# Attention with every matmul tiled in four columns of 32: scores, maximum pass and masks issued as the products with V are

## The chip, the cores and the metric

The kernel runs on one core of a Trainium2 chip, as one launch. The metric is the device time of that core in microseconds, the median of three runs. A core has five engines that run their own instruction streams and meet by semaphores: TensorE (PE, with its weight loads shown apart as PEld), VectorE (DVE), ScalarE (ACT), GpSimd (POOL) and SyncE (SP), which issues most transfers.

## The reference

A layer norm without scale feeds two branches, and the output is the input plus their product. Cut to what matters here:

```python
# x: 2 x 2048 x 1024, fp32; 32 query heads, 8 key/value heads, 32 dimensions per head
xn = layernorm(x)
qkv = xn @ w_qkv.T + b_qkv          # q: 32 heads, k and v: 8 heads
q, k = rope(q), rope(k)
scores = einsum('bqhd,bkhd->bhqk', q, k) / 32
scores = where(blocksparse_causal_mask, scores, lowest)
probs = softmax(scores)             # fp32
ctx = einsum('bhqk,bkhd->bqhd', probs, v)
s = ctx @ w_dense.T + b_dense
g = silu(ffn(xn))                   # a dense layer plus a low-rank, routed term
out = x + s * g
```

The mask lets a block of 64 queries see the 16 newest blocks of keys, every eighth block beside them, and nothing later than itself.

## The kernel before

The program has four stages: the projection (`project`, to about 595 us), the routing weights of the second branch (`route`), attention (`attend`, its main loop from 687 to 2629 us) and the output with both dense products (`finish`). The change lies in `attend`.

`attend` works on 16 groups, a group being one key/value head of one of the two sequences with its four query heads. Its loop has eight rounds of two groups each. Operands are split in high and low halves of fp16 and stacked, so that one matmul over 96 rows gives a score of nearly fp32 accuracy: `q_stack` and `k_stack` have three stacked copies of 32 dimensions, and a 97th row that carries the shift of the exponential.

Four kinds of work stand on TensorE:

- **The maximum pass** (`max_bank`, matmul at line 1429). For 128 queries it computes scores with the queries as the 128 stationary columns and up to 512 keys moving, into one of three PSUM banks; masks are added by a matmul of `ident_bf` (128 stationary columns, bf16) with a mask. VectorE takes the maximum of each row of the bank (line 1325).
- **The row transposes** (`max_row`, line 1436). The maxima of 512 queries, 16 columns of fp16, are turned into a row, copied by VectorE and placed into row 97 of `q_stack` by a transfer.
- **The scores** (`scores`, line 1450). Keys are the 128 stationary columns, up to 512 queries move; masks are added in the same way. ScalarE takes the exponential into `probs`, fp32 (line 1282). One of three further banks.
- **The products with V** (`products`, line 1461) and **the column sums** (`sums`, line 1485). They have 32 stationary columns (V, or ones), and the four heads are issued as four matmuls side by side: head h writes partitions 32h to 32h + 31, with `tile_position=(0, 32h)`. Their operands are fp32, and such a matmul stands as two in the trace, one for each of its two passes. GpSimd adds up to three blocks of `probs` beforehand (lines 1240 and 1244), so that the sums read fewer columns.

The order of all this is written out by a planner in Python (`attention_order`), from estimated costs of each piece, once for one round; every engine's program is made from the same list. Blocks of products and sums stand among scores and maximum banks. A matmul's first instruction waits on the semaphore of its bank, and the last of a piece raises the one that VectorE or ScalarE waits for.

Of the kernel before, what the change touches and what calls it, by code (L numbers as in the profile page):

```python
# [13 lines left out]
P = 128  # L14
B, S, D = 2, 2048, 1024
KC = D // P
N_KV, QH, HD = 8, 4, 32
# [1013 lines left out]
def attend(nc, ctx_parts, w_out, w_hi, w_lo, q_stack, k_stack, v_slot, qk_loaded, load_group,  # L1031
# [15 lines left out]
    with ExitStack() as ctx:  # L1047
# [73 lines left out]
        def freed_by(unit):  # L1121


            adds = sums = 0
            before = unit - PROBRING
            a = 0
            for n, (_, s, c, _, (members, _, steps, direct), _) in enumerate(SUMS):
                at = first_unit(s, c)
                for j, (m, _, _) in enumerate(steps):
                    a += 1  # L1130
                    if before >= 0 and before in [at + x for x in (members[:2] if j == 0 else (m,))]:
                        adds = a
                if before >= 0 and before in [at + m for m, _, _ in direct]:
                    sums = n + 1
            return adds, sums
# [258 lines left out]
        def _(pe):  # L1394
            pe.sem_inc(values_done, VAL0)
            pe.sem_inc(summed, ONE0)
            pe.wait_ge(set_up, 5)

            def wait_max_bank(r, k):

                if isinstance(r, int):
                    if k >= MAXRING:
                        pe.wait_ge(max_read, k + 1)
                else:
                    pe.wait_ge(max_read, r * BANKS + (max(k + 1, LEAD_BANKS + MAX0) if BANKS % MAXRING else k + 1))

            def max_bank(r, k, bank, slot):

                dst = MAXB[k % MAXRING]
                wait_max_bank(r, k)  # L1410
                t = bank["t"]
                w = sum(x for _, x in bank["pieces"])
                first = True
                mms = []
                for i, h in enumerate(bank["heads"]):
                    at = i * w
                    for start, width in bank["pieces"]:
                        mms.append((dst[:, at:at + width], q_stack[slot][0:STACK, h, t * P:(t + 1) * P],
                                    k_stack[slot][0:STACK, start:start + width]))
                        at += width  # L1420
                whole = dst[:, 0:len(bank["heads"]) * w].rearrange("p (h w) -> p h w", w=w)
                if bank["mask"] == "diagonal":
                    mms.append((whole[:, :, w - P:w], ident_bf[:, :],
                                mask_q[:, :].unsqueeze(1).to_broadcast([P, len(bank["heads"]), P])))
                elif bank["mask"] == "late queries":
                    mms.append((whole[:, :, 0:BLK], ident_bf[:, :],
                                mask_late[:, :].unsqueeze(1).to_broadcast([P, QH, BLK])))
                for m, (o, a, b) in enumerate(mms):
                    last = nc.tensor.matmul(o, a, b, start=(m == 0), stop=(m == len(mms) - 1), skip_group_check=True)  # L1429
                last.then_inc(max_full, 1)  # L1430

            def max_row(r, k, n, c, slot):

                wait_max_bank(r, k)
                pe.wait_ge(shift_done, r * 2 * NCH + n + 1)
                nc.tensor.matmul(MAXB[k % MAXRING][0:QH * TILES, 0:P], shift[slot][:, c, :], ident16[:, :], start=True,
                                 stop=True).then_inc(max_full, 1)

            def scores(r, k, s, u, h):
                j, lo, n, diagonal, far = u  # L1440
                dst = SCOREB[k % SCORERING]
                pe.wait_ge(prob_done, r * QH * UNITS + max(k + 1, PROB0))
                mms = [(dst[:, 0:BLK * n], k_stack[s][:, j * P:(j + 1) * P], q_stack[s][:, h, lo * BLK:(lo + n) * BLK])]
                if diagonal:
                    mms.append((dst[:, 0:P], ident_bf[:, :], mask_k[:, :]))
                if far:
                    mms.append((dst[:, BLK * (n - far):BLK * n].rearrange("p (a w) -> p a w", w=BLK), ident_bf[:, :],
                                mask_early[:, :].unsqueeze(1).to_broadcast([P, far, BLK])))
                for m, (o, a, b) in enumerate(mms):
                    last = nc.tensor.matmul(o, a, b, start=(m == 0), stop=(m == len(mms) - 1), skip_group_check=True)  # L1450
                last.then_inc(score_full, 1)

            def products(r, unit, s, c, i, u, last_of_chunk):
# [39 lines left out]
            for kind, m in lead:  # L1493
                if kind == "bank":
                    max_bank(0, k, m, 0)
                    k += 1
                elif kind == "row":
                    max_row(0, k, n, m, 0)
                    k += 1
                    n += 1  # L1500
            with pe.Fori(0, STEPS2) as r:
# [4 lines left out]
                for o in order:  # L1506
                    if o[0] == "bank":
                        if o[1] > 0 and o[1] not in seen:

                            seen.add(o[1])  # L1510
                            pe.wait_ge(qk_loaded[o[1] % 2], LOADS * r + (LOADS if o[1] == 1 else 2 * LOADS))
                        max_bank(r, k, o[2], o[1] % 2)
                        k += 1
                    elif o[0] == "row":
                        max_row(r, k, n, o[2], o[1] % 2)
                        k += 1
                        n += 1
                    elif o[0] == "scores":
                        _, s, c, i, u, h = o
                        if i == 0 and h == 0:  # L1520
                            q = s * NCH + c

                            pe.wait_ge(row_placed[q % 2], ROW0 + PLACED * (NCH * r + q // 2 + 1))
                        scores(r, kk, s, u, h)
                        kk += 1
                    elif o[0] == "values":
                        _, s, c, i, u, last = o
                        products(r, unit, s, c, i, u, last)
                        unit += 1
                    elif o[0] == "sums":  # L1530
                        _, s, c, i, group, last = o
                        sums(r, a, s, c, i, group, last)
                        a += group[1] is not None
# [214 lines left out]
```

## Time and profile before

| what | us |
|---|---|
| median of 3 runs | 3336.67 (3331.5 to 3341.0) |
| profiled execution, span | 3337.4 |
| main loop of attention in it (687 to 2629) | 1942 |
| TensorE busy in that loop | 1760 |
| VectorE, GpSimd, ScalarE busy in it | 1396, 1373, 1083 |
| mean granted TensorE clock, whole span | 0.943 of full |

Busy times of TensorE come from modelled ends of pipelined matmuls, so starts are the safer reading: the distance from one start to the next tells what the engine spent on an instruction. The timeline prints a start, the time until the last one of the group ends, and after "x" how many stood in the row. The profiled execution's span and the median of the runs differ by less than the runs among themselves.

### The profile page before, as it was taken

The numbers are of one execution on the slowest core, as the hardware profiler recorded it, in microseconds if no ns is written. First come the engines' busy times: TensorE is split into PE (matmuls) and PEld (weight loads), VectorE is DVE, ScalarE is ACT, GpSimd is POOL, SyncE is SP. The second block draws the span as 40 slices with busy tenths as digits, with TensorE's granted clock in tenths as the row PEclk, the third lists the DMA queues.
The fourth block names the chain that finished last, engine by engine and source line by source line (L and its number), as shares of the span: only waits on it lengthen the run. The fifth ranks groups of instructions, "written<-read, shape, count | busy, mean of one in ns | idle before, by whom it ended". The sixth has DMA issues, their size and how long they took to land. (4 is left out here: it accounts for less than half of the span.)

```text
span 3337.4 us, 65182 instructions
## 1 busy us (share of the span) xinstructions
PE 3056.3 (92%) x21486; PEld 1366.1 (41%) x21486; DVE 1909.6 (57%) x3052; ACT 1298.9 (39%) x2870; POOL 1605.9 (48%) x682
## 2 busy tenths in 40 slices
PE   5999999589889889889889889999899799999999
PEld 3555555234334334334334333333333344444444
DVE  6566665577767767677677677677677311111111
ACT  3222222245556556556456456555555300000000
POOL 1222222147767767667667668678677411111111
PEclk9999999679989989889899899899999899999999
DMA  7222322222022022022022112202202323131320
GB/s 241 98 95 106 136 70 72 46 37 41 11 45 44 11 41 44 11 42 44 15 47 35 27 35 35 39 22 38 45 14 38 144 82 119 65 120 67 120 80 29
DMA packets 121603, 204.71 MB, mean 61 GB/s; under 512 B 13697, under 2 KB 87553, under 8 KB 117058
## 3 DMA queue, kind: packets, MB, share of 16 engines
q1 hardware_dynamic: 107458, 166.91, 19.5%
q10 hardware_dynamic: 13824, 33.56, 2.8%
q8 instruction: 197, 3.23, 0.4%
q14 instruction: 124, 1.02, 0.1%
HBM read 123.08 MB, written 77.07 MB: 60 GB/s over the span
## 5 line engine op out<-in xcount | busy, mean ns | idle before, releaser
L1325 DVE TENSOR_REDUCE partial<-bank 128x1 f32<-128x512 f32 (+4 forms) x1810 | 1117.9, 664 | 462.4 <-PE bank L1429 455.4
L1282 ACT ACTIVATE probs<-bank 128x512 f32<-128x512 f32 (+6 forms) x2368 | 1004.5, 487 | 849.2 <-PE bank L1450 838.5
L1240 POOL TENSOR_TENSOR added<-probs 128x2048 f32<-128x2048 f32 (+1 forms) x192 | 651.7, 3394 | 527.4 <-PE bank L1485 274.2
L1450 PE MATMUL bank<-q_stack,k_stack 97*128 97x512 f16 (+6 forms) x2368 | 683.8, 339 | 27.5 <-issue 21.7
L1429 PE MATMUL bank<-k_stack,q_stack 96*128 96x512 f16 (+4 forms) x2623 | 635.3, 326 | 51.0 <-DVE partial L1325 43.4
L1461 PE MATMUL bank<-probs,v_slot 128*32 128x512 f32 (+6 forms) x4736 | 519.1, 512 | 0.9
L1244 POOL TENSOR_TENSOR added<-added,probs 128x2048 f32<-128x2048 f32 (+1 forms) x144 | 495.1, 3438 | 20.6 <-ACT probs L1282 10.0
L1450 PEld LDWEIGHTS bank<-q_stack,k_stack 97*128 97x128 f16 x2368 | 219.3, 100 | 537.6 <-ACT probs L1282 246.4
L1645 DVE SCALAR_TENSOR_TENSOR dense<-bank,bias 128x512 f32<-128x512 f32 x64 | 44.3, 692 | 609.6 <-PE bank L1683 609.6
L1606 POOL TENSOR_TENSOR result<-gated,xres 128x512 f32<-128x512 f32 x64 | 80.7, 1262 | 617.9 <-DVE gated L1652 617.9
L588 POOL TENSOR_TENSOR rotated<-by_cos,by_sin 128x512 f32<-128x512 f32 x80 | 136.7, 1709 | 458.0 <-DVE by_sin L798 458.0
L1669 PE MATMUL bank<-w_hi,xt 128*128 128x512 f16 x1024 | 317.4, 381 | 21.4 <-DMA xt<-xt_parts 18.8
L1429 PEld LDWEIGHTS bank<-k_stack,q_stack 96*128 96x128 f16 x2623 | 209.8, 101 | 262.3 <-DVE partial L1325 98.0
L1683 PE MATMUL bank<-w_hi,ct 128*128 128x512 f16 x1024 | 314.2, 379 | 0.0
L1628 ACT ACTIVATE gate<-bank 128x512 f32<-128x512 f32 x64 | 38.2, 597 | 598.8 <-PE bank L1672 598.8
L873 PE MATMUL bank<-xt_hi,w_hi 128*128 128x512 f16 x640 | 243.5, 380 | 6.1 <-DVE natural_z L779 6.1
L873 PE MATMUL bank<-xt_lo,w_hi 128*128 128x512 f16 x640 | 243.3, 380 | 0.0
L873 PE MATMUL bank<-xt_hi,w_lo 128*128 128x512 f16 x640 | 243.3, 380 | 0.0
L1429 PE MATMUL bank<-mask_q,ident_bf 128*128 128x128 bf16 (+2 forms) x890 | 220.8, 248 | 0.0
L1450 PE MATMUL bank<-mask_k,ident_bf 128*128 128x128 bf16 x1024 | 216.8, 228 | 0.0
L1669 PE MATMUL bank<-w_lo,xt 128*128 128x512 f16 x512 | 195.1, 381 | 0.0
L1683 PE MATMUL bank<-w_lo,ct 128*128 128x512 f16 x512 | 193.9, 379 | 0.0
(142 smaller groups left out, 3134.8 us busy)
## 6 DMA issues: line engine op xcount, KB each, us to landing
q_stack<-q_parts SPq DMA_DIRECT2D x102, 256.0 KB, 8.9
xin<-x ACTq DMA_DIRECT2D x32, 512.0 KB, 6.5
xt<-xt_parts SPq DMA_DIRECT2D x16, 1024.0 KB, 7.3
ct<-ctx_parts SPq DMA_DIRECT2D x16, 1024.0 KB, 12.2
xres<-x SPq DMA_DIRECT2D x8, 2048.0 KB, 15.8
out<-result ACTq DMA_DIRECT2D x64, 256.0 KB, 2.0
xt_parts<-xt_hi SPq DMA_DIRECT2D x8, 1024.0 KB, 7.6
xt_parts<-xt_lo SPq DMA_DIRECT2D x8, 1024.0 KB, 11.0
```

Of the source, the lines that this page charges most:

```text
L588: nc.gpsimd.tensor_tensor(rotated[f % 2][:, :], by_cos[f % 2][:, :], by_sin[f % 2][:, :], ALU.add).then_inc(rotated_done, 1)
L873: mm = nc.tensor.matmul(dst[:, 0:width], stay, move, start=(k == 0 and m == 0), stop=(k == KC - 1 and m == 2))
L1240: nc.gpsimd.tensor_tensor(dst, of(members[0]), of(m), ALU.add).then_inc(units_added, 1)
L1244: nc.gpsimd.tensor_tensor(dst, dst, of(m), ALU.add).then_inc(units_added, 1)
L1282: nc.scalar.activation(probs[prob_slot(unit)][:, h, 0:BLK * n], SCOREB[k % SCORERING][:, 0:BLK * n], ACT.Exp, scale=SM_SCALE).then_inc(pro ...
L1325: nc.vector.tensor_reduce(dst, src, AX.X, ALU.max).then_inc(max_read, 1)
L1429: last = nc.tensor.matmul(o, a, b, start=(m == 0), stop=(m == len(mms) - 1), skip_group_check=True)
L1450: last = nc.tensor.matmul(o, a, b, start=(m == 0), stop=(m == len(mms) - 1), skip_group_check=True)
L1461: last = nc.tensor.matmul(CTXB[h * HD:(h + 1) * HD, at:at + BLK * n], v_slot[s][:, j, :], probs[prob_slot(unit)][:, h, 0:BLK * n], start=( ...
L1606: nc.gpsimd.tensor_tensor(result[n % 2][:, :], gated[n % 2][:, :], xres[s][:, t, half * PSUM_BANK:(half + 1) * PSUM_BANK], ALU.add).then_i ...
L1669: nc.tensor.matmul(GATEB[n % 4][:, :], xt[s][part][:, k, toks], w[:, KC + k, cols], start=(k == 0 and m == 0), stop=False)
L1683: last = nc.tensor.matmul(DENSEB[n % 4][:, :], ct[s][part][:, k, toks], w[:, k, cols], start=(k == 0 and m == 0), stop=(k == KC - 1 and m ...
```

## The change

The matmuls at lines 1429 and 1450, each with 128 stationary columns, become four with 32, made by a new helper. Part j takes columns 32j to 32j + 31 of the stationary operand, the whole moving operand, and writes partitions 32j to 32j + 31 of the same bank. The semaphore is raised by the last of the four, as it was by the one before. The row transposes, the products and the sums are not touched.

```diff
+            def by_columns(o, stay, move, start, stop):
+
+                for j in range(P // HD):
+                    part = slice(j * HD, (j + 1) * HD)
+                    mm = nc.tensor.matmul(o[part], stay[:, part], move, start=start, stop=stop,
+                                          skip_group_check=True, tile_position=(0, j * HD))
+                return mm
+
...
                 for m, (o, a, b) in enumerate(mms):
-                    last = nc.tensor.matmul(o, a, b, start=(m == 0), stop=(m == len(mms) - 1), skip_group_check=True)
+                    last = by_columns(o, a, b, m == 0, m == len(mms) - 1)
                 last.then_inc(max_full, 1)
...
                 for m, (o, a, b) in enumerate(mms):
-                    last = nc.tensor.matmul(o, a, b, start=(m == 0), stop=(m == len(mms) - 1), skip_group_check=True)
+                    last = by_columns(o, a, b, m == 0, m == len(mms) - 1)
                 last.then_inc(score_full, 1)
```

TensorE's program in the loop, before, where scores are followed by column sums and products (a row names the output's partitions and columns):

```order
L1450 MATMUL bank<-q_stack,k_stack 128x128
L1450 MATMUL bank<-mask_k,ident_bf 128x128
L1485 MATMUL bank<-added,ones 32x512 x4
L1461 MATMUL bank<-probs,v_slot 32x128 x4
L1429 MATMUL bank<-k_stack,q_stack 128x512
L1429 MATMUL bank<-k_stack,q_stack 128x256 x2
L1429 MATMUL bank<-mask_q,ident_bf 128x2x128
L1485 MATMUL bank<-probs,ones 32x64 x4
```

The same place in the changed program:

```order
L1403 MATMUL bank<-q_stack,k_stack 32x128 x4
L1403 MATMUL bank<-mask_k,ident_bf 32x128 x4
L1493 MATMUL bank<-added,ones 32x512 x4
L1469 MATMUL bank<-probs,v_slot 32x128 x4
L1403 MATMUL bank<-k_stack,q_stack 32x512 x4
L1403 MATMUL bank<-k_stack,q_stack 32x256 x8
L1403 MATMUL bank<-mask_q,ident_bf 32x2x128 x4
L1493 MATMUL bank<-probs,ones 32x64 x4
```

Each full-width matmul has become four (all at the helper's line, 1403), the order of the pieces is the same, and every matmul in these rows now has 32 output partitions. The programs of the other engines hold the same instructions in the same order.

## Rows read from the trace of the kernel before

**Rows 1.** The page, part 1: busy us, share of the span, instructions.

```profile
PE 3056.3 (92%) x21486; PEld 1366.1 (41%) x21486; DVE 1909.6 (57%) x3052; ACT 1298.9 (39%) x2870; POOL 1605.9 (48%) x682
```

**Rows 2.** Stretches: attention's loop, busy us of each engine, granted clock, DMA.

```profile
687.00:2629.00 1942.00, 1760.19 (x15094) 731.60 (x15093) 1395.74 (x2162) 1083.33 (x2511) 1372.71 (x525) 0.93 0.18 33
```

**Rows 3.** Waits of the whole span: us in total, times, longest us.

```profile
ACT probs L1282 <- PE bank L1450: 838.5, 744, 35.1
DVE partial L1325 <- PE bank L1429: 455.4, 523, 9.5
...
PE bank L1436 <- DVE shift L1333: 59.5, 16, 7.0
...
PE bank L1436 <- DVE partial L1325: 37.5, 18, 3.2
```

**Rows 4.** TensorE's matmuls in order of time, third round: start us, us, instruction, count.

```profile
1260.25 0.22 PE L1450 MATMUL bank<-q_stack,k_stack 97*128 97x128 f16 x1
1260.31 0.22 PE L1450 MATMUL bank<-mask_k,ident_bf 128*128 128x128 bf16 x1
1260.46 1.06 PE L1485 MATMUL bank<-added,ones 128*32 128x512 f32 x8
1261.34 0.40 PE L1461 MATMUL bank<-probs,v_slot 128*32 128x128 f32 x8
1261.67 0.61 PE L1429 MATMUL bank<-k_stack,q_stack 96*128 96x512 f16 x3
...
1262.32 0.32 PE L1485 MATMUL bank<-probs,ones 128*32 128x64 f32 x8
1262.58 0.39 PE L1450 MATMUL bank<-q_stack,k_stack 97*128 97x512 f16 x1
```

**Rows 5.** The same, first and last of the third round's 32-column visits.

```profile
1183.00 1.08 PE L1461 MATMUL bank<-probs,v_slot 128*32 128x512 f32 x4
...
1417.73 0.40 PE L1485 MATMUL bank<-probs,ones 128*32 128x128 f32 x8
```

**Rows 6.** The same, a row transpose and the products behind it.

```profile
1315.73 0.22 PE L1436 MATMUL bank<-ident,shift 128*16 128x128 f16 x1
1315.74 1.07 PE L1461 MATMUL bank<-probs,v_slot 128*32 128x512 f32 x8
```

**Rows 7.** The same, in the projection: fp32 matmuls of full width, and others.

```profile
79.35 0.60 PE L818 MATMUL bank<-ident,xin 128*128 128x128 f32 x4
79.88 1.06 PE L842 MATMUL bank<-ident,natural_z 128*32 128x128 f32 x8
...
97.83 1.05 PE L849 MATMUL bank<-lim_t,z_step 32*128 32x8 f32 x8
98.81 0.39 PE L873 MATMUL bank<-xt_hi,w_hi 128*128 128x512 f16 x1
```

**Rows 8.** The same, third round: 64-wide sums with the products right behind.

```profile
1375.18 0.32 PE L1485 MATMUL bank<-probs,ones 128*32 128x64 f32 x8
1375.32 0.40 PE L1461 MATMUL bank<-probs,v_slot 128*32 128x128 f32 x8
```

**Rows 9.** The same, third round: eight 64-wide pieces of full width.

```profile
1231.99 0.40 PE L1429 MATMUL bank<-k_stack,q_stack 96*128 96x64 f16 x8
1232.22 0.28 PE L1429 MATMUL bank<-mask_late,ident_bf 128*128 128x256 bf16 x1
```

**Rows 10.** Instructions by form in attention's loop: count, busy us, mean ns, idle before.

```profile
L1429 PE MATMUL bank<-k_stack,q_stack 96*128 96x512 f16 x1411 | 497.6, 401 | 42.6 <-DVE partial L1325 42.1 <-issue 0.3
L1450 PE MATMUL bank<-q_stack,k_stack 97*128 97x512 f16 x1216 | 414.8, 394 | 27.5 <-issue 21.7 <-ACT probs L1282 3.6
...
L1450 PE MATMUL bank<-mask_k,ident_bf 128*128 128x128 bf16 x1024 | 216.8, 228 | 0.0
L1429 PE MATMUL bank<-mask_q,ident_bf 128*128 128x128 bf16 x768 | 177.6, 231 | 0.0
...
L1450 PE MATMUL bank<-mask_early,ident_bf 128*128 128x64 bf16 x384 | 67.4, 205 | 0.0
...
L1429 PE MATMUL bank<-k_stack,q_stack 96*128 96x64 f16 x768 | 44.4, 194 | 0.0
```

## The prediction

> **What bounds the kernel now.** I read the page first, for the share of each engine, then the stretches, the waits, and last TensorE's instructions in order of time. The page has TensorE busy for 92% of the span and no other engine above 57% [rows 1]. The diff touches the attention stage alone; its eight rounds stand from 687 to 2629 us, and there TensorE is busy 1760 of 1942 us, VectorE 1396, GpSimd 1373, ScalarE 1083 [rows 2]. The waits say who is late: ScalarE's exponentials idle 838.5 us for scores and VectorE's maxima 455.4 us for score banks, while TensorE's own wait for VectorE before the row transposes is 59.5 us in 16 waits [rows 3]. So TensorE's stream of instructions sets the length of this stage, and what is taken out of that stream is mostly taken out of the time.
>
> In order of time the stream shows something that no instruction is charged with [rows 4]. A 128-wide score and its mask follow each other after 0.06 us (1260.25 to 1260.31). The same mask, followed by the column sums, which have 32 stationary columns, takes 0.15 us (1260.31 to 1260.46): 0.09 more. The sums' eight records (four matmuls in two passes each, issued side by side) last 0.88 us, where two passes of 1024 cycles at 2.4 GHz make 0.85: 0.02 to 0.03 for the first weights. The 128-wide products with V then take 0.33 us until the next full-width matmul (1261.34 to 1261.67), where their two passes make 0.21: 0.12 more. At 1262.32 the 64-wide sums take 0.26, which is 0.11 of streaming and 0.14 to 0.15 of the same extras. So whatever the width, a visit to the 32-column matmuls costs 0.09 going in, 0.02 for the first weights and 0.12 coming out: 0.23 us.
>
> Is it the number of columns, or the change between fp16 and fp32? Two places separate these. The row transpose has 16 columns in fp16, and the fp32 products start 0.01 us behind it [rows 6]. And in the projection four full-width fp32 matmuls of 128 columns take 0.53 us up to a 32-column one (79.35 to 79.88), so 0.11 each once 0.09 for going in is taken off [rows 7]; their two passes alone make 0.107. It is the columns. If all matmuls of the stage have 32, the extras have no cause left.
>
> **The change, part by part.** *Removed: the visits.* In the third round I count 90 visits, the first beginning at 1183.00 and the last one's final matmuls standing at 1417.73 [rows 5]. 8 rounds x 90 x 0.23 us = 166 us. Eight visits a round go to or from a row transpose, and most of these lie in waits for VectorE that stay [rows 3]: I count them at nothing, which leaves 8 x 82 x 0.23 = 151 us.
>
> *Added: three more matmuls and three more weight loads for each of those at lines 1429 and 1450.* Those with 512 moving columns are 1411 and 1216, the 128-wide masks 1024 and 768, the 64-wide pieces 768 and 384 [rows 10]. What four fp16 matmuls side by side cost, this trace does not show; it shows fp32 ones. Four of them take as long as one full-width matmul: a 128-wide pass of the products is 0.107 us by the working above, a full-width fp32 matmul 0.11 [rows 4, 7]. Taken over, a set of four with 512 columns costs what one matmul costs now, 0.216 us, and nothing is added. The other end is four in a row, 0.86 us. I take the first, since the nearest row has four streams at once.
>
> The weight loads must then hide behind the set before. The narrowest sets shown are the 64-wide sums at 1375.18: their eight matmuls and eight loads take 0.14 us until the products start, without leaving the tiling, of which the first set is some 0.08 and the second 0.055 [rows 8]. So four loads and four matmuls fit into 0.055 us, and a 128-wide mask, which streams for 0.053 and has a pitch of 0.06 now, loses nothing. A 64-wide set streams for 0.027; eight full-width ones take 0.23 us now, 0.029 each [rows 9]. With four loads it is between 0.029 and 0.055: 0 to 1152 x 0.026 = 30 us for those of rows 10. I take 0.036, 8 us, nearer to the streaming time because the 0.055 of rows 8 is itself all streaming.
>
> *Moved: nothing.* The stream has the same groups in the same order on all engines, and the semaphore steps stay on the last of four. No transfer, wait or buffer is added; other queues see only that TensorE comes sooner.
>
> *What is late next.* With 151 us less the stage is 1791 us, of which VectorE is busy 78% and GpSimd 77% by their sums above; neither becomes the bound of the stage. But TensorE already waits 59.5 + 37.5 us for VectorE before row transposes [rows 3], at points where it then arrives sooner. I give back a fifth of the gain there and to short stretches in which GpSimd's additions are the slowest: 151 - 30 = 121 us. Less the 8 us of narrow sets: 113 us.
>
> *Sum.* The profiled execution has a span of 3337.4 us, and the median of three runs, 3336.7, is the same within the 0.3% that a measurement of this kernel can tell. 3337 - 113 = 3224; I say 3222. Its own range: 3171 if all 166 us are realised and the loads hide, 3270 if a third is given back (101 us left) and the narrow sets cost their 30.
>
> **Rivals.**
> 1. *The narrow weight loads become the bound, and the kernel is slower.* The trace has one row for loads that do not hide: line 849, 128 fp32 columns against 8 moving ones, eight in 0.98 us, 0.12 each [rows 7]. If four 32-column loads one after another cost as much as one such load, every set that streams for less is paced by 0.12: 1792 masks x (0.12 - 0.06) = 108 us and 1152 narrow pieces x (0.12 - 0.029) = 105 us, 213 us in all against 121 of gain: 3337 + 92 = 3429. It decides from about 0.09 us a set on. Against it: the 0.055 of rows 8 with four loads in it. 8%. The Trainium skill speaks for this rival: TensorEngine Tiling (Array Packing), Restrictions, says that column tiling turns the fast weight load off, and TensorE: Matmul & The Clock Gate, LDWEIGHTS, gives a load's time as its columns divided by 1.2, so that four of 32 columns in a row are 107 ns (an estimate from that page). By it the sum would be some 190 us of loss against the same gain; the trace's 0.055 us for four loads says that they do not stand in a row.
> 2. *Four fp16 streams do not fit at full speed.* fp32 moves one column in two cycles, fp16 in one, so rows 4 do not prove it. At half speed the 2627 matmuls of 512 columns alone lose 2627 x 0.216 = 567 us: 3337 + 567 - 121 = 3780. For it: only that no row shows fp16 in four. Against it: bytes per cycle are the same. 4%. The Trainium skill, TensorE: Matmul & The Clock Gate, Measured speedup against the span model, has three column tiles of 512 at 2.38 times rather than 3; no run here shows that, and by it a set of four would cost about a quarter more, some 140 us on the 512-wide ones, which alone undoes the gain.
> 3. *TensorE cannot be fed fast enough.* The matmuls shown in rows 10 become 16,700 more, with as many loads, beside 15,094 in the stage [rows 2]. The fastest rate that a row shows with loads is 16 matmuls and loads in 0.14 us, 9 ns each [rows 8]; a set of eight would need 0.07. That puts 0.041 on 1152 narrow pieces and 0.01 on 1792 masks: 65 us. 121 - 65 = 56: 3281. For it: the score pieces come in bursts behind semaphores, and the engine has four times as many instructions to get through for the same columns. Against it: over the whole stage 24 ns per instruction remain. 12%.
> 4. *The freed time is waited away* at the row transposes and GpSimd's additions, because TensorE's lead is bounded by three banks either way: within 10 us of now, 3337. Against it: the 838.5 and 455.4 us for which the others wait [rows 3]. 4%.
>
> **How the numbers follow.** Forecast 72%, rivals 1 to 4 at 8, 4, 12 and 4%. Faster by over 0.3% is the forecast and rival 3, 84%; the same 4%; slower 12%. The range runs from 3170 to 3310: it holds the forecast's own range, rival 3, and leaves out the two slow ones and part of the fourth.
>
> **What would show it.** In the profile after: full-width forms gone from the stage, four times as many matmuls at the changed line; the step from products to scores as long as the products stream, without 0.12, and masks followed by sums after 0.06 rather than 0.15; sets of 512 columns 0.216 us apart. The stage takes about 1830 us in place of 1942, ScalarE's wait for scores falls by some 100 us, VectorE's wait for banks likewise, and TensorE's wait before row transposes grows. Wrong if 512-wide sets stand clearly more than 0.22 us apart (rival 2), if masks do at 0.07 or 0.12 (rivals 3, 1), or if the steps in and out remain.

## The result: 0.9% slower, and the profile after

| | before | after |
|---|---|---|
| median, us | 3334.86 (4 runs, 3331.5 to 3341.0) | 3365.73 (4 runs, 3361.6 to 3370.4) |
| after / before | | 1.0088, 95% interval 1.0073 to 1.0104 |
| span of the profiled execution, us | 3337.4 | 3366.5 |
| mean granted clock over the span | 0.943 | 0.934 |

The forecast was 3222 with a range of 3170 to 3310. The time is outside it, on the other side of the time before.

The page of the kernel after begins as below; it answers to [rows 1]. Behind the shares of the engines stands a line of its third part (queue and kind: packets, MB, share of 16 DMA engines).

```profile
PE 2935.6 (87%) x44220; PEld 1565.0 (46%) x44220; DVE 1865.9 (55%) x3052; ACT 1299.4 (39%) x2870; POOL 1612.9 (48%) x682
...
q8 instruction: 368, 6.03, 0.8%
```

TensorE has twice the instructions and 121 us *less* busy time (3056.3 before). So the engine does its work faster, and the kernel takes longer. The same line of the page of the kernel before:

```profile
q8 instruction: 197, 3.23, 0.4%
```

This queue carries instructions. A packet is 3.23 MB / 197 = 16 KB, and the 2.80 MB that came on top, divided by 2 x 22,734 more matmuls and weight loads, are 62 bytes an instruction. In the following this is read as TensorE's instruction stream, and a packet as a chunk of it; the places of the pauses below bear that out.

The stretch of attention's loop, which answers to [rows 2] (span, busy us of PE, PEld, DVE, ACT and POOL, granted clock, DMA share, GB/s):

```profile
687.00:2651.00 1964.00, 1639.45 (x37616) 931.10 (x37608) 1355.00 (x2166) 1083.90 (x2511) 1379.47 (x525) 0.92 0.18 34
```

It is 22 us longer than the 1942 of before, though TensorE is busy 121 us less in it. Its instructions at a place like that of [rows 4] (start us, us, instruction, count; a row may hold several sets of four):

```profile
1517.79 0.39 PE L1403 MATMUL bank<-k_stack,q_stack 96*32 96x512 f16 x4
1518.00 0.23 PE L1403 MATMUL bank<-q_stack,k_stack 97*32 97x128 f16 x4
1518.06 0.23 PE L1403 MATMUL bank<-mask_k,ident_bf 128*32 128x128 bf16 x4
1518.12 1.03 PE L1493 MATMUL bank<-added,ones 128*32 128x512 f32 x8
1518.97 0.39 PE L1469 MATMUL bank<-probs,v_slot 128*32 128x128 f32 x8
1519.19 0.61 PE L1403 MATMUL bank<-k_stack,q_stack 96*32 96x512 f16 x12
1519.63 0.28 PE L1403 MATMUL bank<-mask_q,ident_bf 128*32 128x256 bf16 x4
1519.74 0.28 PE L1493 MATMUL bank<-probs,ones 128*32 128x64 f32 x8
1519.85 0.39 PE L1403 MATMUL bank<-q_stack,k_stack 97*32 97x512 f16 x4
1520.07 0.39 PE L1403 MATMUL bank<-mask_early,ident_bf 128*32 128x512 bf16 x4
```

Read the steps between the starts. Mask to sums: 0.06 us, where it was 0.15. Sums to products: 0.85, the bare streaming. Products to the maximum pass: 0.22, where it was 0.33. The 64-wide sums take 0.11, where they took 0.26. A set of four of 128 columns takes 0.06 and one of 512 takes 0.21 to 0.22 (first and last steps), as one full-width matmul did. Every extra that the prediction charged to a visit is gone and none has come instead. The loss is not in these rows. It is in the waits of the whole span (us in total, times, longest), beside [rows 3]:

```profile
ACT probs L1282 <- PE bank L1403: 848.4, 745, 35.2
DVE partial L1325 <- PE bank L1403: 522.3, 501, 9.0
...
PE bank L1403 <- issue: 167.0, 60, 9.5
...
PE bank L1444 <- DVE shift L1333: 65.9, 16, 7.5
...
PE bank L1444 <- DVE partial L1325: 18.6, 10, 3.6
```

The third line is the one that has grown: 167.0 us in which TensorE waits for nothing that the profile shows, neither a semaphore nor a buffer (an unexplained wait, in what follows). Before, the line of that kind was 7 waits, one at each return of the loop:

```profile
PE bank L1450 <- issue: 21.7, 7, 3.4
```

One of the 60 in order of time, in the fourth round:

```profile
1439.58 0.24 PE L1403 MATMUL bank<-q_stack,k_stack 97*32 97x128 f16 x4
1439.64 0.23 PE L1403 MATMUL bank<-mask_k,ident_bf 128*32 128x128 bf16 x3
1447.21 0.29 PE L1403 MATMUL bank<-mask_k,ident_bf 128*32 128x128 bf16 x1 [7.34 <-issue]
1447.32 0.62 PE L1403 MATMUL bank<-k_stack,q_stack 96*32 96x512 f16 x4
```

TensorE stops *inside* a set of four: three matmuls of a mask are issued and the fourth comes 7.3 us later. No semaphore stands between the four of a set, so it is the instruction itself that isn't there. What SyncE had issued just before (start us, us of issuing, transfer, count):

```profile
1434.60 2.83 SPq L372 DMA_DIRECT2D q_stack<-q_parts  x6
1437.63 1.29 SPq L376 DMA_DIRECT2D k_stack<-k_parts  x3
1439.10 0.35 SPq L377 DMA_DIRECT2D v_slot<-v_parts  x1
1439.75 0.35 SPq L1146 DMA_DIRECT2D wst<-w_out  x1
```

These are the ten transfers that bring the next group's q, k and v, and a weight block behind them. What the 16 DMA engines did during the pause, 1439.7 to 1447.2 us (packets, MB, share of 16 engines):

```profile
q1 hardware_dynamic: 260, 0.87, 101.2%
q8 instruction: 1, 0.02, 1.5%
```

All 16 engines are full of the loads, and one chunk of instructions comes through among them. It is recorded from 1443.92 us on for 1.75 us, and TensorE goes on 1.5 us behind its end.

The other pauses show the same in the trace. The loop has 32 unexplained waits of 2 us and more, the 7 returns among them, and each of them ends 1.2 to 1.8 us behind the end of a chunk. Their places fit as well: of the 41 unexplained waits of over 1 us, any two that follow each other without a return at either one lie a whole multiple of 256 matmuls and weight loads apart, in all 26 cases. A chunk of 16 KB divided by 256 is 64 bytes, beside the 62 an instruction above. So TensorE stops where one chunk ends, and goes on when the next one has come.

In the loop the kernel after fetches this many chunks, some 40 in each of the eight rounds:

```profile
q8 instruction: 319, 5.23, 1.2%
```

and the kernel before, some 19 a round, beside the same 60.84 MB of other transfers:

```profile
q8 instruction: 150, 2.46, 0.5%
```

### The profile page after: what moved, and what is told of

It is laid out like the page before. It is cut to its first block and busy times, and to the rows that moved or that the text cites. A ratio compares the mean times of both kernels' runs of the same rounds, so it can differ in the third digit from the quotient of the medians.

```text
span 3366.5 us, 110650 instructions
## 1 busy us (share of the span) xinstructions
PE 2935.6 (87%) x44220; PEld 1565.0 (46%) x44220; DVE 1865.9 (55%) x3052; ACT 1299.4 (39%) x2870; POOL 1612.9 (48%) x682
## 5 line engine op out<-in xcount | busy, mean ns | idle before, releaser
L1403 PE MATMUL bank<-q_stack,k_stack 97*32 97x512 f16 (+6 forms) x9472 | 742.2, 341 | 128.1 <-issue 119.7
L1403 PE MATMUL bank<-k_stack,q_stack 96*32 96x512 f16 (+4 forms) x10492 | 679.5, 330 | 46.2 <-DVE partial L1325 39.1
L1403 PEld LDWEIGHTS bank<-q_stack,k_stack 97*32 97x32 f16 x9472 | 299.4, 100 | 412.4 <-issue 220.3
L1403 PEld LDWEIGHTS bank<-k_stack,q_stack 96*32 96x32 f16 x10492 | 263.8, 101 | 215.5 <-DVE partial L1325 94.3
L1403 PE MATMUL bank<-mask_k,ident_bf 128*32 128x128 bf16 x4096 | 246.2, 228 | 41.8 <-issue 41.5
L1403 PE MATMUL bank<-mask_q,ident_bf 128*32 128x128 bf16 (+2 forms) x3560 | 246.5, 248 | 5.4 <-issue 5.4
```

Of the source, the lines that this page charges most:

```text
L1403: mm = nc.tensor.matmul(o[part], stay[:, part], move, start=start, stop=stop, skip_group_check=True, tile_position=(0, j * HD))
```

## The experiments

Theory 1: the tiling gains about what was forecast, and the loss is chunks of TensorE's instructions that come late behind the group loads. Against it stand two that need no loads: the added instructions cost time in themselves (rival 3 of the prediction), or the lead that TensorE wins is waited away (rival 4), and the pauses are only where that shows. Every ratio is against the kernel before in the same job, whose median was 3334.6 to 3339.3 us.

**1 and 2. The loads nearly taken away, in either kernel.** In the loop each of the ten transfers moves what belongs to 64 tokens in place of 2048 (of v, 16 of its 512 columns); their number and the place of their issue stay. The second slot is loaded once in full ahead of the loop, with TensorE's wait for it counted accordingly, so the attention works on the first two groups' data throughout: the data of the other groups are left out, the instructions are not. The edit, shortened:

```diff
+FEW = 64
 ...
-            def load_group(eng, slot, n):
+            def load_group(eng, slot, n, w=S):
 ...
-                toks = slice(slot * S, (slot + 1) * S)
+                toks = slice(slot * S, slot * S + w)
 ...
+            load_group(sp, 1, 0)
 ...
-                load_group(sp, 1, r)
+                load_group(sp, 1, r, FEW)
 ...
-                            load_group(sp, 0, r + 1)
+                            load_group(sp, 0, r + 1, FEW)
```

> The tiled kernel, but each round's two group loads of q, k and v move only the first 64 tokens (as many transfers, about a thirtieth of the bytes), so the attention works on the first two groups' data throughout. Theory 1: in the tiled kernel TensorE's instruction chunks (368 of 16 KB in place of 197) wait behind these loads; 31 stalls of TensorE near them, 140 us in all, go, and the time is 3366 - 120 = about 3245 (3220 to 3275). Theory 2: chunks come too late because the narrow matmuls eat them faster than a chunk can be fetched at all, loads or none: 3350 or more. Theory 3: the loss is in the tiled matmuls themselves or in VectorE and GpSimd: 3350 or more, with the stalls near the loads shown as waits for other engines.

> The same cut of the loads in the kernel before, the control: theory 1 has almost nothing for it, since two instructions per matmul leave the chunks many microseconds of slack: 3315 to 3335 against 3335. If it gains 100 us as well, the loads hurt by something other than instruction chunks (ports or memory), and theory 1 falls.

Measured: tiled 3212.74 us, 0.9627 (0.9611 to 0.9643); full width 3326.39 us, 0.9962 (0.9949 to 0.9974). The tiled kernel gained more than theory 1 had given it; the full-width one came as expected. The tiled kernel's loop and waits:

```profile
687.00:2496.00 1809.00, 1600.59 (x37576) 895.93 (x37572) 1364.67 (x2163) 1078.50 (x2511) 1379.87 (x525) 0.94 0.06 18
```

```profile
ACT probs L1285 <- PE bank L1406: 707.0, 713, 35.2
DVE partial L1328 <- PE bank L1406: 356.7, 462, 9.0
...
PE bank L1447 <- DVE shift L1336: 64.1, 16, 7.5
...
PE bank L1406 <- issue: 35.4, 35, 3.4
...
PE bank L1447 <- DVE partial L1328: 29.5, 10, 3.6
```

Same instructions, same order, 368 chunks again, and the loop is 155 us shorter. The unexplained waits go from 167.0 to 35.4 us, which is 132 of it; TensorE's busy time goes from 1639 to 1601 us at a granted clock of 0.94 in place of 0.92, another 39; the rest is given back in other waits, which grow (before the row transposes, VectorE's maxima cost 29.5 us where they cost 18.6). The full-width kernel's line did not move:

```profile
PE bank L1453 <- issue: 21.6, 7, 3.3
```

So with small loads tiling is worth 3326.4 - 3212.7 = 114 us, and the loads cost the tiled kernel 3365.7 - 3212.7 = 153 us and the full-width one some 12. Rival 4 falls with it for this order of the work: the lead isn't waited away. Beside the returns the tiled kernel keeps some 28 short waits in that line, 14 us in all (35.4 less 21.6), that need no loads; nearly all of them too end 1.2 to 1.6 us behind a chunk.

**3 and 4. The same loads, not all at once.** All bytes are moved. The ten transfers of a group are issued one at a time, each behind a later unit of products with V, in place of ten in a row.

```diff
+SPREAD = 1
 ...
-                load_group(sp, 1, r)
 ...
+                done = 0
+                pending = [(1, r, i) for i in range(10)]
                 for o in order:
+                    if o[0] == "values":
+                        done += 1
 ...
+                        if pending and done % SPREAD == 0:
+                            sp.wait_ge(values_done, VAL0 + r * UNITS + done)
+                            sp.sem_inc(spaced, 1)
+                            slot, g, i = pending.pop(0)
+                            load_group(sp, slot, g, [i])
 ...
-                            sp.wait_ge(values_done, VAL0 + r * UNITS + UNITS // 2)
-                            load_group(sp, 0, r + 1)
+                            pending += [(0, r + 1, i) for i in range(10)]
+                for slot, g, i in pending:
+                    load_group(sp, slot, g, [i])
```

> The tiled kernel with all its work; the ten transfers of a group load are issued one at a time, one behind each block of products with V, in place of ten at once. Theory 1: a chunk then waits behind one transfer at most, and the three long stalls a round (7.6, 3.1 and 8.1 us) shrink: 3366 - 60 to 110 = 3255 to 3305, which beats the kernel before (3335). Theories 2 and 3: 3350 to 3370, no change.

> The full-width kernel before with its group loads issued one at a time, the control for the tiled kernel that gained 127 us by it (3238.8). Theory 1 (the loads cost the tiled kernel its instruction chunks): the full-width one gains no more than it did with small loads, 12 us: 3320 to 3340. If it gains 50 us or more, spreading is good for another reason.

Measured: tiled 3238.84 us, 0.9706 (0.9689 to 0.9723), better than the 3255 to 3305 expected; full width 3328.71 us, 0.9972 (0.9953 to 0.9992), as expected. The tiled kernel's unexplained waits:

```profile
PE bank L1420 <- issue: 59.4, 45, 3.4
```

The longest is 3.4 us where it was 9.5. With every byte still moved, 127 us come back: what costs is not the bytes as such but that they come in a row.

**5. More instructions at full width.** The opposite test: no tiling, but the score and maximum matmuls of 256 moving columns or more are cut in four along these columns (the masks of that width are not). The columns stay the same, the instructions grow.

```diff
+            def in_pieces(mms):
+                out = []
+                for o, a, b in mms:
+                    n = 4 if len(o.shape) == 2 and o.shape[1] >= 256 else 1
+                    w = o.shape[1] // n
 ...
+                mms = in_pieces(mms)
                 for m, (o, a, b) in enumerate(mms):
```

> The kernel before, full width, but every score and maximum matmul of 256 and more moving columns is cut into four along the moving columns: some 23,000 more instructions in the loop (the tiled kernel has 45,000 more), the same columns, and the visits to 32-column matmuls keep their price. Theory 1: stalls appear at the group loads as in the tiled kernel, about half to all of their 140 us, and 2757 x 8 ns = 22 us of pitch: 3410 to 3490. Theory 3 (the tiling itself): no new stalls, 3345 to 3365. Theory 2: stalls all over, not at the loads, 3350 to 3400.

Measured: 3415.73 us, 1.0225 (1.0208 to 1.0242), inside what theory 1 gave. Instructions and unexplained waits:

```profile
q8 instruction: 251, 4.11, 0.5%
```

```profile
PE bank L1461 <- issue: 58.5, 15, 4.5
...
PE bank L1496 <- issue: 35.5, 7, 5.7
```

94 us, where the kernel before has 21.7: the same 7 returns and 15 waits of 2.5 to 5.7 us, each of which ends 1.3 to 1.8 us behind a chunk. So the pauses come without any tiling. What this doesn't tell is whether the instructions cost by themselves too; run 9 does.

**6. Finer still, tiled.** As run 3, with each q transfer halved by heads and v halved: 17 transfers a group (the lines are shortened).

```diff
-                        moves.append((q[at:at + HALF, :, :], ...))
+                        for g in range(2):
+                            moves.append((q[at:at + HALF, 2 * g:2 * g + 2, :], ...))
-        LOADS = 10 * 16
+        LOADS = 17 * 16
```

> The tiled kernel with the group loads in 17 transfers in place of 10, the q and v ones halved, again one behind each block of products. Theory 1: a chunk waits behind half as much, and what is left between spread (3238.8) and small loads (3212.7) shrinks further: 3215 to 3235. If the rest is the price of the bytes themselves or of chunks that are late without loads, 3235 to 3245.

Measured: 3221.64 us, 0.9648 (0.9629 to 0.9666), as expected. It does all the work and beats both kernels.

```profile
687.00:2504.50 1817.50, 1599.24 (x37560) 895.49 (x37556) 1365.42 (x2160) 1078.24 (x2511) 1379.36 (x525) 0.94 0.13 37
```

```profile
PE bank L1465 <- DVE shift L1354: 66.6, 16, 7.5
PE bank L1424 <- issue: 41.8, 38, 3.5
```

The four ways to load make an order in the tiled kernel: ten in a row 3366 us and 167.0 us of unexplained waits, ten spread 3239 and 59.4, seventeen spread 3222 and 41.8, hardly anything loaded 3213 and 35.4.

**7. The visits themselves, without tiling.** The planner of the full-width kernel is made to stay with products and sums once it is there, and to hold sums back until a block of products is due, so that there are 147 changes between the two kinds in a round in place of 179.

```diff
+        if narrow:
+            options = [(r, 0, k) if k in ("values", "sums") and r <= pe + STAY else (r, p, k) for r, p, k in options]
+        elif len(options) > 1 and not (values and values[0][0] <= pe):
+            held = [o for o in options if o[2] != "sums" or pe - o[0] > HOLD]
+            options = held or options
 ...
+            pe += VISIT if was != narrow else 0.0
```

> The full-width kernel with another order, all work kept: the planner holds column sums back until a block of products with V is issued, so that the program changes between 32 and 128 columns 147 times a round in place of 179, 16 visits fewer. No instruction is added. The price of a visit in the prediction, 0.23 us, gives 8 x 16 x 0.23 = 29 us, of which four fifths stay: 3337 - 23 = 3314 (3305 to 3325). If the visits cost nothing in the end, or the new order costs as much elsewhere, 3330 or more.

Measured: 3266.89 us, 0.9785 (0.9768 to 0.9801): 71 us gained and not some 23. A miss: the order did more than save visits. The waits that [rows 3] put before the row transposes (59.5 and 37.5 us) are nearly gone, and another, for VectorE's maxima, has grown from 43.4 us to 72.5:

```profile
ACT probs L1292 <- PE bank L1460: 696.9, 646, 35.0
...
PE bank L1439 <- DVE partial L1335: 72.5, 27, 4.3
...
PE bank L1446 <- DVE partial L1335: 14.5, 25, 0.8
...
PE bank L1446 <- DVE shift L1343: 1.3, 4, 0.3
```

This run therefore can't be used to price a visit. The price stands on the steps of the timeline, which are gone in the tiled kernel; runs 1 and 2 bear out the sum, not the single price.

**8. Run 6 with the order of run 7.** Both edits together.

> The tiled kernel with the group loads in 17 spread transfers (3221.6) and the order of the kernel with fewer visits (3266.9), all work kept. That order gained 71 us at full width, of which 16 visits a round account for 29 at most; the rest came with TensorE's waits before row transposes, 96 us in all before and 16 in that order. In the tiled kernel visits cost nothing, so only the second part can be had: 3221.6 - 42 = 3180 (3160 to 3205). If the order's gain was the visits after all, 3215 to 3230.

Measured: 3268.57 us, 0.9804 (0.9771 to 0.9837). A miss: 89 us over the expectation, slower than run 6 by 47 us and within 2 us of run 7. The loop, and TensorE's waits:

```profile
687.00:2544.00 1857.00, 1618.17 (x37564) 873.66 (x37558) 1355.70 (x2160) 1089.20 (x2511) 1370.13 (x525) 0.96 0.12 36
```

```profile
PE bank L1434 <- DVE partial L1356: 71.3, 21, 4.4
PE bank L1434 <- issue: 53.9, 50, 2.8
...
PE bank L1524 <- POOL added L1275: 48.3, 40, 4.3
```

TensorE now waits for VectorE's maxima and GpSimd's additions, at a better clock (0.96) than in run 6. That order takes much the same time a round, full width or tiled: 1870 us in run 7's loop, 1857 here. TensorE is busy 94 us less in the second (1712.5 and 1618.2), and the gain is lost again in its waits: unexplained ones of 53.9 us, where run 7 has 21.4, and those for VectorE and GpSimd. So in this order something like rival 4 does happen. Which chain bounds it I haven't shown; it stays open.

**9. Run 5 with small loads.** Edits of runs 5 and 2 together.

> The full-width kernel with its wide matmuls cut into four along the moving columns (3415.7) and with the group loads of 64 tokens only, so the attention works on the first two groups' data. Theory 1: the long stalls at the loads go (5.4 and 4.7 us a round), and what stays is the pitch of the extra matmuls, 22 us over the full-width kernel with small loads (3326.4): 3340 to 3360. If the cut matmuls cost by their number and not by the loads: 3390 or more.

Measured: 3318.62 us, 0.9954 (0.9937 to 0.997). It is under the 3340 to 3360 expected, since the 22 us counted for the pitch of the added matmuls did not come. Its unexplained waits are back at those of the loop's returns:

```profile
PE bank L1464 <- issue: 21.8, 7, 3.4
```

So the extra full-width instructions cost nothing by themselves (3319 beside 3326 us for run 2; against the kernel before 0.9954 and 0.9962, the same within their intervals), and all of the 97 us between runs 5 and 9 needs both the instructions and the loads. For the cut kernel that leaves nothing to a cost of the instructions alone.

| median, us | loads as before | small loads |
|---|---|---|
| full width | 3335 to 3339 | 3326 |
| full width, cut in pieces | 3416 | 3319 |
| tiled | 3366 | 3213 |

## Why the prediction was wrong

- **The visits: right.** The steps that made up the 0.23 us are gone from the timeline. With small loads the loop's busy time falls from 1748 us (run 2, clock 0.93) to 1601 (run 1, clock 0.94), so by 147, where the sum had 151 less 8; a part of that is the better clock.
- **Sets of four in fp16 at full speed: right.** Sets of 512 stand 0.21 to 0.22 us apart in the timeline. Rival 2 is out, and the 140 us worked out beside it did not come.
- **The narrow sets: right, and under 8 us.** Masks of 128 keep their 0.06. Over the loop, at the full clock, a 64-wide piece of the maximum pass takes 0.031 us in four where it took 0.029 in one, and a 64-wide mask 0.032 in both (medians), which makes some 2 us for all of them. Rival 1 is out: loads of 32 columns in four do hide here.
- **"What is late next": the size came out, the place did not.** Some 30 us were to be given back, for the most part before the row transposes, and the waits there were to grow. They did not: 65.9 + 18.6 us after, 64.1 + 29.5 in run 1, beside 59.5 + 37.5 before. What run 1 gives back is short waits for chunks (14 us in the line shown) and small ones for other engines. The fifth was a guess, so that the 114 us of runs 1 and 2 come within 1 us of the sum's 113 is partly luck. ScalarE's wait fell by 131 us in run 1, of a forecast 100. In the kernel as changed it *rose* by 10, since the scores came late in the pauses.
- **"Moved: nothing … No transfer, wait or buffer is added": this is the step that failed.** The change adds transfers, those of its own instructions: 171 chunks of 16 KB, all but two of them in the loop. The DMA rows count them on the same 16 engines as the group loads, and the page of before had a line for them (197 packets). TensorE goes through a chunk in half the time that it had before, so a chunk that is a few us late is now late for TensorE. That cost 153 us where the forecast had nothing. 114 - 153 is a loss of 39; it came to 31 because the full-width kernel loses some 8 to 12 us to the same loads.
- **Rival 3, "TensorE cannot be fed fast enough", had the right name and the wrong price.** I priced it as a rate, 9 ns an instruction at the narrowest sets, and set against it a mean of 24 ns an instruction over the stage. Neither can see a supply that stops, and waits of up to 9.5 us are no rate; run 9 has the added instructions and no pauses. The rate itself was too fast as well: in nearly all short waits of run 1, where next to no loads are in the way, TensorE could start on the next chunk 3.5 to 5.3 us after it had started on the one before, which is 14 to 21 ns for each of 256 instructions. The question to price was: what stands in front of a chunk when it is asked for, and how long does TensorE last on what it has? With the ten loads in front of it the answer was 7.3 us at the place shown.
- **The clock.** The granted clock of the loop fell from 0.93 to 0.92 and rose to 0.94 in runs 1 and 6. After the pause shown the granted clock is 0.50, the lower of its two levels (1.2 and 2.4 GHz), from 1444.2 to 1451.0 us; in the whole loop that level stands for 324 us in the changed kernel and for 213 in run 1. In runs 1 and 6 TensorE is busy 1601 and 1599 us, so of the 1639 us of the changed kernel some 40 are what the same columns took longer at the lower level. The pauses cost once as idle time, and a second time in that.

The Trainium skill, Runtime: NRT & Kernel Launch, Instruction fetch mechanics, says that an engine's instructions come in blocks of 16 KiB over a DMA queue of the sequencer's own, and that the cost of it is mostly hidden. The block's size agrees with the trace (3.23 MB in 197 packets). "Mostly hidden" held for the kernel before, whose unexplained waits are the loop's returns, and not for the kernel after, where 153 us hang on chunks that come late. A rule that speaks to the cause is in DMA: Bandwidth & Descriptors, Queues, rings and completion order: a DMA engine takes its queues in turn, a packet at a time. No run here shows in which order an engine takes its packets.

What is shown and what is inferred: that TensorE stops at the end of a chunk and goes on behind the arrival of the next is shown (all pauses of 2 us and more, and the multiples of 256); that the long pauses need both the instructions and the loads is shown (the table above), and that fewer bytes at a time shorten them (runs 3 and 6). That a chunk stands behind packets of the loads on its DMA engine is inferred from the DMA rows of one pause and from that order. Whether fewer instructions for the same tiling would do as well as spread loads was not tried.

## What to carry to other kernels

An edit that multiplies instructions adds transfers, even where it adds no transfer in the code: look at the page's line for instruction packets, and at what else fills the DMA engines when that engine runs fastest. Where bulk loads are issued in a row into such a stretch, spread them; here the same tiling went from 3366 to 3222 us by that alone, while the full-width kernel hardly noticed it (3329 beside 3338). A rate from a mean hides a supply that stops, so bound such a term by the longest stretch in which it could be shut off.

## What the runs showed of the hardware

- Four fp16 or bf16 matmuls of 32 stationary columns side by side, each with its weight load, kept the pace of one full-width matmul: 0.21 to 0.22 us for 512 moving columns, 0.06 for 128, 0.03 for 64.
- Changing between full-width and 32-column matmuls cost 0.23 us there and back, and these steps were gone when no change was left.
- More instructions on TensorE cost nothing that could be measured where the loads were nearly taken away (251 chunks in place of 197: 3319 beside 3326 us), and short waits of 14 us in all with 368 chunks (run 1). Beside full DMA engines they cost pauses, the longest 5.7 us with 251 chunks and 9.5 with 368.
- TensorE's instructions came in chunks of 16 KB, 256 instructions each; after a wait of 2 us or more TensorE went on 1.2 to 1.8 us behind the end of a chunk's transfer.
- A return of the loop costs the full-width kernel's TensorE 3.1 us (21.7 us in 7 waits).
